# An xLSTM tower with routed experts: the causal mask moved from GpSimd into a skewed DRAM-to-DRAM transfer, and the work of the state update moved to VectorE

## The edit

- `stab_dram` now has two rows of 128 for each (sequence, head): the stabilisers, and a constant row of -1e30, written once. A transfer from DRAM to DRAM reads, for partition p, the 128 elements that begin at p, and writes them to `skewed` p elements further on: 128 x 32 pieces of 512 bytes. Read as 128 x 4096, `skewed` is the broadcast stabilisers with -1e30 wherever the token stands before the partition's own. A plain load brings it into `decay`. The two `affine_select`s are gone.
- The store of the stabilisers waits for VectorE's `row_stab` and no longer for ScalarE's row factors.
- k is weighted (not v), by VectorE as it copies it out of PSUM; ScalarE's plain copy of k and GpSimd's `v_w` are gone.
- The state is decayed by VectorE instead of GpSimd, with a fifth column of factors that TensorE turns.
- The orders change: TensorE projects the second half of v and gates before the scores, and turns the gates before the first attention product; VectorE makes the gate rows before it sums sequence 0 and before it normalises rows; ScalarE's v copies and gate exponential stand further ahead among the exponentials of `decay`.

```diff
@@ sync
             def stabilisers(st):
-                wait_apart(sp, (pe_in, 16), (row_factors, 4 * st.n + 4))
+                wait_apart(sp, (masks_out, 64), (row_steps, 5 * st.n + 5))
+                wait_dma(sp, skewed_out, st.before)
+                sp.dma_start(stab_dram[st.g][:, 0, :], row_stab[:, :]).then_inc(stab_out[st.g], 16)
+                wait_dma(sp, stab_out, st)
                 wait_dma(sp, decay_in, st.before)
-                sp.dma_start(stab_dram[st.g].rearrange("(r w) -> r w", w=RW), row_stab[:, :]).then_inc(stab_out[st.g], 16)
-                wait_dma(sp, stab_out, st)
+                rows, table = stab_dram[st.g], skewed[st.g]
+                sp.dma_start(bass.AP(table.tensor, table.offset, [[GH * L + 1, P], [L, GH], [1, L]]),
+                             bass.AP(rows.tensor, rows.offset, [[1, P], [2 * L, GH], [1, L]])).then_inc(skewed_out[st.g], 16)
+                wait_dma(sp, skewed_out, st)
                 wait(sp, heads_out, G, st.before, G)
-                sp.dma_start(decay[st.g][:, :, :].rearrange("p r w -> p (r w)"), stab_dram[st.g].partition_broadcast(P)).then_inc(decay_in[st.g], 16)
+                sp.dma_start(decay[st.g][:, :, :].rearrange("p r w -> p (r w)"), table[0:P * GH * L].rearrange("(p n) -> p n", p=P)).then_inc(decay_in[st.g], 16)
...
@@ tensor, slot
                 if pv.exists:
                     project_down(pv, False)
+                if not is_last(st):
+                    project_vg(nx, (2, 3))
                 score(st, 0)
                 if ppp.exists:
                     rank(ppp)
-                if not is_last(st):
-                    project_vg(nx, (2, 3))
                 score(st, 1)
+                if not is_last(st):
+                    turn_gates(nx)
                 attend(st, 0)
-                if not is_last(st):
-                    turn_gates(nx)
...
@@ vector
+            def weigh_k(st):
+                wait(dve, cols_kept, 1, st, 1)
+                for j in range(2):
+                    wait(dve, k_T, 2, st, j + 1)
+                    wait(dve, update_out, G, st.prev, G)
+                    V.tensor_tensor(k_tm[:, 2 * j:2 * j + 2, :].rearrange("p b (h e) -> p (b h) e", h=NH), PJ[j][:, :].rearrange("p (r e) -> p r e", e=DH),
+                                    cols[st.g][:, 3, j * GH // 2:(j + 1) * GH // 2].unsqueeze(2).broadcast_to([P, GH // 2, DH]), ALU.mult).then_inc(k_tm_kept, 1)
+
+            def decay_state(st):
+                wait(dve, state_kept, G, st.prev, G)
+                V.tensor_tensor(state_d[:, :, :, :].rearrange("p b h e -> p (b h) e"), state[st.g][:, :, :, :].rearrange("p b h e -> p (b h) e"),
+                                cols[st.g][:, 4, :].unsqueeze(2).broadcast_to([P, GH, E1]), ALU.mult).then_inc(state_decayed, 1)
...
@@ vector, slot
                 if pv.exists:
                     gate_output(pv)
+                weigh_k(st)
+                if not is_last(st):
+                    bias_gates(nx, (0, 1))
                 if ppp.exists:
                     choose(ppp)
-                if not is_last(st):
-                    bias_gates(nx, (0, 1))
+                decay_state(st)
                 if pv.exists:
                     add_residual(pv)
-                weigh_scores(st, range(0, 4))
+                if not is_last(st):
+                    bias_gates(nx, (2, 3))
+                weigh_scores(st, range(0, 2))
+                if not is_last(st):
+                    sigmoid_gates(nx)
+                weigh_scores(st, range(2, 4))
                 if ppp.exists:
                     place_rows(ppp)
-                if not is_last(st):
-                    bias_gates(nx, (2, 3))
-                    sigmoid_gates(nx)
                 weigh_scores(st, range(4, 8))
+                if not is_last(st):
+                    gate_rows(nx)
+                sum_heads(st, 0)
                 if pp.exists:
                     normalise_rows(pp)
-                sum_heads(st, 0)
-                if not is_last(st):
-                    gate_rows(nx)
...
@@ scalar, slot (MID 2 -> 3, LATE 4 -> 5, EARLY stays 1)
-                keep_k_tm(st)
+                if not is_last(st):
+                    keep_v(nx, (0, 1))
                 exp_weights(st, range(EARLY if started else 0, MID))
-                if not is_last(st):
-                    keep_v(nx, (0, 1))
-                exp_weights(st, range(MID, LATE))
                 if not is_last(st):
                     keep_v(nx, (2, 3))
                     exp_gates(nx)
+                exp_weights(st, range(MID, LATE))
+                if not is_last(st):
+                    log_gates(nx)
                 if ppp.exists:
                     exp_top(ppp)
                 exp_weights(st, range(LATE, NH))
-                if not is_last(st):
-                    log_gates(nx)
...
@@ gpsimd (the functions mask, weigh_v and decay_state, gone with their calls)
-                wait_apart(pool, (ident_ready, 1), (decay_in[st.g], 16 * (st.c + 1)))
-                for j in range(2):
-                    m = decay[st.g][:, j * GH // 2:(j + 1) * GH // 2, 0:L]
-                    Q.affine_select(out=m, in_=m, compare_op=ALU.is_ge, fill=MASKED, base=0,
-                                    pattern=[[0, GH // 2], [1, L]], channel_multiplier=-1).then_inc(masked, 1)
...
-                    weigh_v(st.next)
-                    mask(st.next)
-                    decay_state(st.next)
```

More of the change, by code:

```diff
@@ L95, in build @@
     GH = G * NH
-    RW = L + 1
     VT = 10
@@ L124, in build @@
     table_po = nc.dram_tensor("table_po", (VOCAB, PO), F32, kind="Internal").ap()
-    stab_dram = nc.dram_tensor("stab_dram", (2, GH * RW), F32, kind="Internal").ap()
+    stab_dram = nc.dram_tensor("stab_dram", (2, GH, 2, L), F32, kind="Internal").ap()
+    skewed = [nc.dram_tensor(f"skewed{g}", (P * GH * L + P,), F32, kind="Internal").ap() for g in range(2)]
     with ExitStack() as ctx:
@@ L182, in mix @@
                 return mixer_ctx.enter_context(nc.sbuf_tensor(name, shape, dt))
-            decay = [mix(f"decay{g}", [P, GH, RW]) for g in range(2)]
+            decay = [mix(f"decay{g}", [P, GH, L]) for g in range(2)]
             y = mix("y", [P, KT, GT])
@@ L197, in build @@
             ones_row = mix("ones_row", [GH, L])
+            masked_rows = mix("masked_rows", [P, L])
             ids_T = mix("ids_T", [P, NC + 1, B], I32)
@@ L211, in build @@
             v1 = [mix(f"v1{g}", [P, G, KT, HPK, HPK, E1]) for g in range(2)]
-            v_w = mix("v_w", [P, GH, E1])
             gates = mix("gates", [P, G, 2, NH])
@@ L222, in build @@
             m_carry = [mix(f"m_carry{g}", [GH, 1]) for g in range(2)]
-            row_f = mix("row_f", [GH, 4, L])
-            row_stab = mix("row_stab", [GH, RW])
-            cols = [mix(f"cols{g}", [P, 4, GH]) for g in range(2)]
+            row_f = mix("row_f", [GH, 5, L])
+            row_stab = mix("row_stab", [GH, L])
+            cols = [mix(f"cols{g}", [P, 5, GH]) for g in range(2)]
             state = [mix(f"state{g}", [P, G, NH, E1]) for g in range(2)]
@@ L341, in build @@
         stab_out = sem2("stab_out")
+        masks_out = sem("masks_out")
+        skewed_out = sem2("skewed_out")
         decay_in = sem2("decay_in")
@@ L344, in build @@
         cols_kept = sem("cols_kept")
-        masked = sem("masked")
-        v_weighted = sem("v_weighted")
         state_decayed = sem("state_decayed")
@@ L456, in build @@
         EARLY = 1
-        MID = 2
-        LATE = 4
+        MID = 3
+        LATE = 5
         def is_last(st):
@@ L507, in slot @@
                     stabilisers(st.next)
+            sp.wait_ge(zeroed, 1)
+            for g in range(2):
+                table = skewed[g]
+                sp.dma_start(stab_dram[g][:, 1, :], masked_rows[0:GH, :]).then_inc(masks_out, 16)
+                sp.dma_start(bass.AP(table.tensor, table.offset + (GH - 1) * L + 1, [[GH * L + 1, P - 1], [1, L]]), masked_rows[0:P - 1, :]).then_inc(masks_out, 16)
             stabilisers(Step(0, 0))
@@ L718, in turn_factors @@
                         wait(pe_, xn_T_kept, 1, st.prev.prev.prev, 1)
-                for j in range(4):
+                for j in range(5):
                     last = T.transpose(SC[3][:, j * GH:(j + 1) * GH], row_f[:, j, :], ident[0:GH, 0:GH])
@@ L746, in attend @@
                     wait(pe_, k_tm_kept, 2, st, 2)
-                    wait(pe_, v_weighted, 1, st, 1)
                 if b >= 2:
@@ L750, in attend @@
                 for k in range(KT):
-                    at = b * NH + k * HPK
                     last = T.matmul(u[:, k * HPK * E1:(k + 1) * HPK * E1], k_tm[:, b, k * P:(k + 1) * P],
-                                    v_w[:, at:at + HPK, :].rearrange("p h e -> p (h e)"), start=True, stop=True)
+                                    own_blocks(v1[st.g])[:, b * KT + k], start=True, stop=True)
                 last.then_inc(update_out, 1)
@@ L801, in slot @@
                     rank(ppp)
```

(54 more changed lines are left out.)

## What the kernel has to compute

```python
def step(carry, inp):                       # the state, from chunk to chunk
    C, n, m = carry
    kk, vv, g, a = inp
    m_new = jnp.maximum(g + m, a.max(-1))
    kbar = kk * jnp.exp(a - m_new[..., None])[..., None]
    dec = jnp.exp(g + m - m_new)
    C_new = dec[..., None, None] * C + jnp.einsum('bhld,bhle->bhde', kbar, vv)
    n_new = dec[..., None] * n + kbar.sum(-2)
...
logD = vecB[..., :, None] - vecB[..., None, :] + Ic[..., None, :]
mask = jnp.tril(jnp.ones((chunk, chunk), bool))
logD = jnp.where(mask, logD, -jnp.inf)
...
Dmat = jnp.exp(logD - m_comb[..., None])
Smat = jnp.einsum('bhcid,bhcjd->bhcij', qc, kc) * qk_scale * Dmat
```

## The kernel as it stood

| what | value |
|---|---|
| time, median of 3 runs | 2045.13 us (2042.15 to 2046.14) |
| the profiled execution | 2040.83 us, its span 2039.1 us |
| granted TensorE clock, mean | 0.879 of full speed |
| busy share of the span | PE 76%, PE weight loads 60%, DVE 64%, POOL 53%, ACT 43% |
| store of the stabilisers, 32 times | first issued at 73.5 us, last at 1410.4 us |
| affine_select of `decay` | 64 of 2.353 us, 149.4 us in all |
| load of `decay`, 2064.0 KB, 32 times | 8.3 us from issue to landing (median) |
| exponentials of `decay` on ACT | 1024 of 0.391 us, 311.5 us in all |

### Profiler output for the unedited kernel

One profiled execution on the slowest core, in us unless ns is written; L12 is line 12 of the kernel. 1 busy time (PEld: TensorE's weight loads), 2 busy tenths in 40 slices (PEclk: granted clock), 3 DMA queues, 4 the chain that ended last, 5 costly groups with the idle time before them and its releaser, 6 DMA issues. The chain is left out here.

```text
span 2039.1 us, 36528 instructions
## 1 busy us (share of the span) xinstructions
PE 1548.6 (76%) x10339; PEld 1232.2 (60%) x10339; DVE 1313.8 (64%) x3980; ACT 867.4 (43%) x2126; POOL 1074.2 (53%) x1009
## 2 busy tenths in 40 slices
PE   2598988888888878888888888888539998886000
PEld 1476767666777766776776676776527776654000
DVE  4367788777777778777887877877653333544222
ACT  1545544445554444554444555444215554442000
POOL 1334565565655556565555656556440004776776
PEclk8799999888898989999998988889859999998555
DMA  3432333323223322322232322233133335665333
GB/s 95 149 100 96 99 97 102 108 84 96 97 87 99 120 84 86 98 96 94 95 114 84 100 93 91 90 106 103 49 102 131 132 133 177 212 206 168 102 105 86
DMA packets 128041, 222.47 MB, mean 109 GB/s; under 512 B 20895, under 2 KB 84677, under 8 KB 123845
## 3 DMA queue, kind: packets, MB, share of 16 engines
q1 hardware_dynamic: 85509, 124.45, 18.1%
q0 software_dynamic: 30912, 76.07, 13.2%
q10 hardware_dynamic: 11520, 20.98, 2.7%
HBM read 160.82 MB, written 60.61 MB: 109 GB/s over the span
## 5 line engine op out<-in xcount | busy, mean ns | idle before, releaser
L1653 POOL DMA_INDIRECT expert_rows<-slot_out,slot_idx x256 | 245.5, 959 | 276.4 <-issue 274.3
L728 PE MATMUL bank<-v,decay 128*128 128x132 f32 x2048 | 313.7, 301 | 89.5 <-DVE decay L979 89.5
L728 PEld LDWEIGHTS bank<-v,decay 128*128 128x128 f32 x2048 | 278.1, 208 | 100.9 <-DVE decay L979 95.7
L1420 ACT ACTIVATE decay<-decay,cols 128x128 f32<-128x128 f32 x1024 | 311.5, 391 | 1.0 <-POOL decay L1582 1.0
L1594 POOL DMA_INDIRECT slot_in<-xn,slot_i x256 | 252.4, 986 | 95.8 <-issue 77.0
L1601 POOL TENSOR_TENSOR v_w<-v,cols 128x1056 f32<-128x1056 f32 x32 | 63.5, 1986 | 392.0 <-DVE cols L1002 380.6
L979 DVE TENSOR_TENSOR decay<-bank,decay 128x512 f32<-128x512 f32 x256 | 168.1, 688 | 65.3 <-ACT decay L1420 54.6
L674 PE MATMUL bank<-wvg,xm 128*128 128x272 f32 x512 | 171.8, 491 | 49.8 <-ACT xm L1393 48.3
L866 PE MATMUL bank<-tile_xT,w_now 128*128 128x512 f32 x320 | 157.1, 614 | 31.4 <-DVE tile_xT L1265 31.3
L1582 POOL TENSOR_SCALAR_AFFINE_SELECT decay<-decay 128x2048 f32<-128x2048 f32 x64 | 149.4, 2353 | 40.3 <-DMA decay<-stab_dram 40.3
L674 PEld LDWEIGHTS bank<-wvg,xm 128*128 128x128 f32 x512 | 114.4, 235 | 85.1 <-ACT xm L1393 38.2
(11 more groups left out here) (187 smaller groups left out, 2982.5 us busy)
## 6 DMA issues: line engine op xcount, KB each, us to landing
decay<-stab_dram SPq DMA_DIRECT2D x32, 2064.0 KB, 8.3
tile_rows<-slot_in SPq DMA_DIRECT2D x80, 256.0 KB, 2.6
slot_out<-tile_out ACTq DMA_DIRECT2D x80, 256.0 KB, 2.0
h<-h_sb SPq DMA_DIRECT2D x32, 256.0 KB, 2.2
h_again<-h SPq DMA_DIRECT2D x32, 256.0 KB
out<-out_rows SPq DMA_DIRECT2D x32, 256.0 KB, 2.7
slot_in<-xn,slot_i POOLq DMA_INDIRECT x256
expert_rows<-slot_out,slot_idx POOLq DMA_INDIRECT x256
```

The source lines that it names most:

```text
L728: last = T.matmul(o[:, k * HPK * E1:(k + 1) * HPK * E1], decay[st.g][:, b * NH + k * HPK + r, 0:L], v1[st.g][:, b, k, r, :, :].rearrange(" ...
L1420: last = A.activation(e, e, ACT.Exp, bias=cols[st.g][:, 0, b * NH + h:b * NH + h + 1])
L1653: Q.indirect_dma_start(out=expert_rows[st.g][:, j, :], out_offset=None, in_=slot_out[0:rows, :], in_offset=bass.IndirectOffsetOnAxis(ap=sl ...
```

## Measured

Change in run time: +16.6%.

The changed kernel takes 2379.07 us (median of 4 runs, 2375.96 to 2386.15), the one before 2043.64 us beside it: a ratio of 1.166, interval 1.1629 to 1.1691. The prediction was 1970 us, with a range of 1895 to 2085. The stabiliser stores tell where the time went: they are issued from 73.0 to 1737.3 us, so the mean step is (1737.3 - 73.0) / 31 = 53.7 us, where it was 43.1. The 10.6 us more, 31 times, are 329 of the 335 us.

A forecast was written before the change was run, and what follows sets the result against it. The prediction saw 32 steps of some 43 us bound by a ring of waits through VectorE, ScalarE and TensorE, beside a second ring through DRAM; it counted 2.3 us less a step, 75 us in all, giving 1970 us, range 1895 to 2085.

The forecast's parts named there:

- the ring: Second ring in each tower step, from xm through gates, DRAM, mask and SiLU to next xm: near 42 to 43 us.
- The size of the transfer: Skewed DRAM-to-DRAM transfer in the second ring: 2 MB at 8 us at least from timed stores, taken as 10 us.
- its rival: Skewed transfer of 4096 unaligned pieces takes 16 us or more, SiLU waits each step, 2110 us; slower given 0.31.
- GpSimd's mask against VectorE: In each step, h_tm falls from 2.56 to 1.2 us, a 24-column add from 1.72 to 0.2: 2.9 us.
- the k product and the state decay on VectorE: VectorE's added work, about 2.7 us a step, mostly fills its waits for v and the down projection.
- The new orders: In the second ring, the gate rows come about 4 us sooner, with 2.5 us of slack left before the SiLU.
- sooner exponentials: On ScalarE, losing its k copy gets the exponentials done sooner, perhaps 1 us more.

## Looking back

### Why the prediction was wrong

**The main cause.** The kernel is slower because a 22.4 us DRAM-to-DRAM transfer was put in series into the ring that sets the step: gates, stabilisers to DRAM, skewed copy, load of decay, first exponentials, SiLU, next gates. With the transfer undone and all else kept, the kernel took 2059.7 us instead of 2379.1. Most of these 319 us are waiting: with the same transfer issued beside the work, and decay not waiting for it, the kernel took 2149.5 us, 230 less than when it waits; with neither transfer nor mask it took 2061.5, so the traffic alone cost 88 there. In the changed kernel the terms of the ring, 18.4 + 1.4 + 22.6 + 7.8 + 2.6 = 52.8 us, are already a whole step, so how much of the traffic is paid there besides the waiting is not shown.

**The size of the transfer: the step that failed.** The prediction took 10 us, from a 256 KB store in 512-byte pieces that landed in 2.2 us and a 16 KB one in 1.4, which scales to about 8 us for 2 MB. It landed in 22.4 us: this term of the sum was less than half of what it had to be. That scaling came from aligned pieces with SBUF on one side. With the same 4096 pieces all aligned, the next DMA was issued 12.8 us after the copy instead of 22.6, and the kernel took 2142.1 us (one run). So the aligned copy was worth about 13 instead of 10, and the 4-byte offsets of sources and destinations nearly 10 us more, a factor of 22.6 / 12.8 = 1.8. Even this kernel, whose copy is near the predicted 10 us, is 100 us slower than the one before: the size of the copy was not the only thing wrong, as the orders and the traffic show below. The prediction named unaligned pieces only in its rival ("16 us or more, 2110 us"), which has the right sign and is too small.

The Trainium skill, DMA: Bandwidth & Descriptors, section How a descriptor splits into AXI transactions, says that each transaction has to start from an address aligned to 256 bytes, so a 512-byte piece that begins off such a boundary needs three transactions instead of two. By that rule, an estimate, the copy grows by up to 1.5; the runs agree in direction but showed 1.8, and with sources and destinations aligned together they do not tell which side cost more.

**The ring: right but for that term.** The prediction put this ring, from one SiLU to the next, at 42 to 43 us with a transfer of 10 us. Put in 22.4 and it says 54.4 to 55.4; the step is 53.7. The load, the store and the issues came out as read from the rows of before (7.8 us against 8.2, 1.4 and 1.4). The gate rows, which it expected about 4 us sooner, are ready 18.4 us after the SiLU, where it was 23.2. Only one term was off, but that term stands in a ring, where each microsecond is paid 32 times.

**GpSimd's mask against VectorE: right in kind, and the gain was real.** While GpSimd masked, two of VectorE's operations were slow; in the changed kernel the 1024-column product `h_tm` fell from 2.56 to 1.22 us and a 24-column add from 1.72 to 0.18, as estimated (2.9 us a step). With only the mask left out of the kernel before it took 2002.8 us (ratio 0.980), a gain of 39 us or 1.2 a step, since GpSimd's decay of the state then ran beside h_tm in its place. With the weighting and the state decay moved to VectorE too, in the old orders, it took 1954.0 us (0.956), which is 88 us of gain where the prediction counted 2.5 us a step, 80 us. That gain holds with the k product and the state decay on VectorE (0.68 us twice, and 1.25), as the prediction said; what they cost by themselves was not run. The Trainium skill, SBUF — State Buffer, section SBUF: two separate sides, names a shared port pair of VectorE and GpSimd that is locked for a whole instruction, also by a VectorE operation with two SBUF inputs against a GpSimd operation that reads SBUF. This trace agrees: both slow operations read SBUF twice, and in the kernel before without its mask h_tm took 1.22 us where it began 0.1 us ahead of GpSimd's state decay, which then took 2.97, and 2.91 us where it began 0.2 us behind it, which then took 1.99.

**The new orders: the second step that failed.** The prediction credited them with gate rows about 4 us sooner and, with ScalarE's k copy gone, perhaps 1 us a step of sooner exponentials. The first came true: without the transfer it is 17 us from the SiLU to the stabilisers with the new orders and 21 with the old. But as long as no transfer makes this ring set the step, it is worth nothing, and the orders cost 107 us: 2061.5 us with them against 1954.0 with the old ones, both without transfer and mask. Putting the gate rows and the sums of sequence 0 ahead of the row normalisation made TensorE wait 2.6 us for the normalised rows in each step. The sum of TensorE's waits hardly changed, though: 5.8 us a step with the new orders, 5.1 with the old (200 to 1300 us). What changed was its granted clock, 0.89 against 0.96 in the mean, and with it the time that the same matmuls take: 38.4 us of a step against 35.8. That is 2.6 of the 3.2 us between the steps. In one step with the new orders the clock was 0.59 over 7.6 us and 0.52 over 3 us, each time right behind waits; in one with the old orders it was 1.00 throughout. No run held the clock and changed the waits, so that the placing of the waits lowers the clock is read from these rows and not shown apart. The Trainium skill, TensorE: Matmul & The Clock Gate, section HAM oscillation — how this bites in real kernels, tells of a kernel that waits some 3 to 5 us for a DMA in each pass of its loop and starts each pass at the lower clock. These rows look alike, but the longest wait before a fall was 2.6 us here.

**What was left out of the sum.** The traffic of the copy: 88 us where nobody waits for the copy. 76 of them show as a gap on VectorE, once in a pass of the loop, of 8.4 us instead of 2.0. Its cause stays open. In the changed kernel the gap is 4.8 us and lies ahead of ScalarE's wait for decay, so it does not lengthen the ring.

**The account.** Going from the kernel before, in steps that were each run: mask gone and work moved, -88 us; new orders, +107; the copy's traffic, +88; waiting for the copy, +230. Together +337, measured +335; differences of runs in a chain close by themselves, so this is no proof of the parts. In another order they would be priced otherwise: once the copy sets the step, the new orders shorten the ring by the 4 us a step of the sooner gate rows (an estimate from 21 and 17 us), so the changed kernel need not pay their 107. That was not run.

### What to carry to other kernels

Find the ring that sets the step and write out its terms before adding a DMA hop to it: 5 us of GpSimd work that cost 1.2 us of a step was swapped for 22 us in the ring, and the step grew by 10.6. Never size a DRAM-to-DRAM copy of small, offset pieces from an aligned store; measure the copy by itself. When orders are changed to make one result sooner, ask which result becomes later and who waits for it, and compare the granted clock beside the waits. Here the fastest of the runs was the one that took the GpSimd work away and left the orders alone; it leaves out the mask too, so its 1954 us are what a free mask would give and not what a kernel has reached.

### What was not expected of the hardware

- 4096 pieces of 512 bytes from DRAM to DRAM took 12.8 us aligned and 22.6 us with offsets of a multiple of 4 bytes, each counted from the issue to that of the next DMA.
- A copy that nobody waits for cost 2.8 us a step (88 / 32), and a wait of VectorE with no releaser in the profile grew from 2.0 to 8.4 us, once in two steps.
- TensorE's waits of nearly the same sum a step (5.8 and 5.1 us), differently placed, came with a mean granted clock of 0.89 in one kernel and 0.96 in the other between 200 and 1300 us.
- Of two operations of VectorE and GpSimd that meet, the one that began first kept its time and the other took 1 to 1.7 us longer: 1.22 and 2.97 us in one step, 2.91 and 1.99 in the next.
